# The highest score over the partitions: by a TensorE product and a VectorE maximum instead of a GpSimd reduction

## What was changed

The reduction on GpSimd and its semaphore go. TensorE multiplies the tops, broadcast along the columns as the stationary operand, with the identity, which puts all 128 tops on every partition (`spread_tops`, at s = 1 of an odd half and once at the start). VectorE takes the maximum of that block from PSUM (`score_peak`, at s = 4). The block lies in the last quarter of bank X1, which the turned rows of half G - 2 also use at s = 3, so TensorE waits there until the maximum is taken.

```diff
@@ -8,7 +8,6 @@
 ALU = mybir.AluOpType
 ACT = mybir.ActivationFunctionType
 AX = mybir.AxisListType
-RMAX = bass.bass_isa.ReduceOp.max
 F32 = mybir.dt.float32
 F32R = mybir.dt.float32r
 BF16 = mybir.dt.bfloat16
@@ -215,6 +214,7 @@
         EARLY = 4
         s_raw = X1[:, 256:256 + 2 * BT].rearrange("p (t s) -> p t s", s=2)
         rk = X1[:, 0:(HT + 1) * EXPERTS]
+        tops = X1[:, 3 * P:4 * P]
 
         inner = inner_matrices(t.plain)
         last_hi, last_lo = last_matrices(t.arena)
@@ -278,7 +278,7 @@
         std1_ready = sem("std1_ready")
         s_ready = sem("s_ready")
         norm = sem("norm")
-        peak_ready = sem("peak_ready")
+        tops_spread = sem("tops_spread")
         cols_ready = sem("cols_ready")
         r_turned = sem("r_turned")
         r_saved = sem("r_saved")
@@ -328,7 +328,7 @@
         pad_ready = sem("pad_ready")
         pads_saved = t.pads_saved
 
-        (N_RAW, N_RSTD, N_S12, N_TOP, N_REL, N_ROW0, N_ROW1, N_SCALE, N_MSCALE, N_BIAS, N_RT) = range(1, 12)
+        (N_RAW, N_RSTD, N_S12, N_TOP, N_PEAK, N_REL, N_ROW0, N_ROW1, N_SCALE, N_MSCALE, N_BIAS, N_RT) = range(1, 13)
         NORMS = N_RT
         C_BENT, C_COLW, C_FAINT, C_ROW = range(1, 5)
         COLS = C_ROW
@@ -551,10 +551,6 @@
             pool.affine_select(out=tri[:, :], in_=ones[:, :], compare_op=ALU.is_gt, fill=0.0, base=0,
                                pattern=[[1, P]], channel_multiplier=-1).then_inc(const_ready, 1)
 
-            def find_peak(b):
-                pool.wait_ge(norm, b * NORMS + N_TOP)
-                pool.partition_all_reduce(peak[:, :], top[:, :], P, RMAX).then_inc(peak_ready, 1)
-
             def scatter(g):
                 pool.wait_ge(route, (g + 1) * ROUTES)
                 for u in range(HT):
@@ -565,13 +561,10 @@
                             rows_of(n)[:, u % QUAD, :], None, bounds_check=LIST_ROWS - 1
                             ).then_inc(scattered[n % XRING], 16)
 
-            find_peak(0)
             with nc.allow_non_contiguous_dma(reason="biases, one number for each partition"):
                 pool.dma_start(t.bias_all[:, 0, :, :], A["b1"].rearrange("e (m p) -> p e m", p=P)).then_inc(biases_in, 16)
                 pool.dma_start(t.bias_all[:, 1, :, :], A["b2"].rearrange("e (m p) -> p e m", p=P)).then_inc(biases_in, 16)
             for G in range(HALVES):
-                if G % 2 == 1 and arriving(G) is not None:
-                    find_peak(arriving(G))
                 if exists(G - 3):
                     scatter(G - 3)
             pool.wait_ge(q_ready, STEPS)
@@ -684,6 +677,12 @@
                                      stop=(k == KF - 1), skip_group_check=True)
                 return done
 
+            def spread_tops(b):
+
+                pe.wait_ge(norm, b * NORMS + N_TOP)
+                pe.matmul(tops, top[:, 0:1].to_broadcast([P, P]), t.ident[:, :], start=True, stop=True,
+                          skip_group_check=True).then_inc(tops_spread, 1)
+
             def turn_rows_terms(b):
                 pe.wait_ge(cols_ready, b * COLS + C_ROW)
                 pe.transpose(X1[0:BT, P:2 * P], r_col[:, :], t.ident[:, :]).then_inc(r_turned, 1)
@@ -707,6 +706,7 @@
                     done.then_inc(s_ready, 1)
             pe.wait_ge(ident_ready, 1)
             pe.wait_ge(norm, N_RAW)
+            spread_tops(0)
             turn_rows_terms(0)
             pe.wait_ge(small_in, 64)
             pe.wait_ge(const_ready, 1)
@@ -718,7 +718,13 @@
                         step(G, s)
                     if s % 2 == 0 and exists(G - 1):
                         project(G - 1, s // 2)
+                    if s == 1 and G % 2 == 1 and bn is not None:
+                        if exists(G - 3):
+                            pe.wait_ge(turned_copied, (G - 3) * 2 + 2)
+                        spread_tops(bn)
                     if s == 3 and exists(G - 2):
+                        if G % 2 == 1 and bn is not None:
+                            pe.wait_ge(norm, bn * NORMS + N_PEAK)
                         turn_rows(G - 2, 0)
                     if s == 5 and exists(G - 2):
                         router_hidden(G - 2, 0)
@@ -1031,8 +1037,12 @@
                 after_norm(b, N_S12)
                 dve.tensor_reduce(top[:, :], s12[:, :, 1], AX.X, ALU.max).then_inc(norm, 1)
 
+            def score_peak(b):
+                dve.wait_ge(tops_spread, b + 1)
+                dve.tensor_reduce(peak[:, :], tops, AX.X, ALU.max).then_inc(norm, 1)
+
             def relative(b):
-                dve.wait_ge(peak_ready, b + 1)
+                after_norm(b, N_PEAK)
                 dve.tensor_scalar(rel[:, :], s12[:, :, 1], peak[:, 0:1], FLOOR, ALU.subtract, ALU.max).then_inc(norm, 1)
                 dve.tensor_scalar(row0[:, :], s12[:, :, 0], peak[:, 0:1], 1.0 - SLOPE, ALU.add, ALU.mult).then_inc(norm, 1)
 
@@ -1243,6 +1253,7 @@
             token_rstd(0)
             score(0)
             score_top(0)
+            score_peak(0)
             relative(0)
             row_bounded(0)
             convert(0)
@@ -1274,6 +1285,8 @@
                         token_rstd(bn)
                     if s == 2 and odd:
                         score_top(bn)
+                    if s == 4 and odd:
+                        score_peak(bn)
                     if s == 3 and exists(G - 2):
                         elu(G - 2, 1)
                     if s == 3 and exists(G - 3):
```

## The computation

```python
x = x + gnn(layernorm(x), adj, W, a)
x = x + ffn(layernorm(x), ...)          # 6 experts, top 2, three layers

def gnn(x, adj, W, a):
    h = jnp.matmul(x, W)
    s1 = jnp.einsum('bnf,f->bn', h, a1)
    s2 = jnp.einsum('bnf,f->bn', h, a2)
    e = leaky_relu(s1[:, :, None] + s2[:, None, :], negative_slope=0.2)
    attention = softmax(jnp.where(adj[None] > 0, e, NEG_BIG), axis=-1)
    return elu(jnp.matmul(attention, h))
```

## Baseline

| what | value |
|---|---|
| time, median of 3 runs | 1867.59 us |
| the profiled execution's own time / its span | 1868.32 us / 1866.3 us |
| TensorE (PE) busy | 1703.6 us, 91% |
| VectorE (DVE) busy | 1546.9 us, 83% |
| ScalarE (ACT) busy | 1261.3 us, 68% |
| GpSimd (POOL) busy | 787.3 us, 42% |
| TensorE's steps of the attention (L620) | 3072 products, 786.9 us |
| GpSimd's reductions (L556) | 8, median 318 ns |

### Its profile

How to read it: one execution, slowest core, us unless ns; L and a number is a source line. 1 busy time by engine, 2 the same in 40 slices (tenths; PEclk the granted TensorE clock), 3 DMA queues, 4 the chain that set the end, 5 groups by cost and what they waited for, 6 DMA issues and landing times. The chain is left out here.

```text
span 1866.3 us, 31081 instructions
## 1 busy us (share of the span) xinstructions
PE 1703.6 (91%) x8828; PEld 1406.8 (75%) x8829; DVE 1546.9 (83%) x3584; ACT 1261.3 (68%) x2098; POOL 787.3 (42%) x580
## 2 busy tenths in 40 slices
PE   3999999989989989899899983899999999999994
PEld 3777777768768768678678862788888888888883
DVE  5899789888788897887889876788888888888883
ACT  3357578567576576585677652677887878788783
POOL 1000004314303403412412456777767677676775
PEclk9999999999999999999999986999999999999997
DMA  7643324324324334234223246466666656565654
GB/s 244 221 147 102 113 69 142 122 78 152 123 91 134 125 100 143 99 108 142 91 100 105 80 164 226 127 120 102 122 102 109 117 98 125 98 125 94 115 91 48
DMA packets 156874, 224.56 MB, mean 120 GB/s; under 512 B 14448, under 2 KB 131824, under 8 KB 156784
## 3 DMA queue, kind: packets, MB, share of 16 engines
q1 hardware_dynamic: 104080, 152.64, 25.2%
q0 software_dynamic: 52704, 70.83, 21.5%
HBM read 131.53 MB, written 91.87 MB: 120 GB/s over the span
## 5 line engine op out<-in xcount | busy, mean ns | idle before, releaser
L620 PE MATMUL acc<-arena 128*128 128x512 f32 x3072 | 786.9, 408 | 66.1 <-DVE arena L996 62.2
L620 PEld LDWEIGHTS acc<-arena 128*128 128x128 f32 x3072 | 575.5, 191 | 221.8 <-DVE arena L996 73.2
L1696 POOL DMA_INDIRECT out<-bytes,token x280 | 466.0, 1664 | 203.4 <-issue 107.5
L563 POOL DMA_INDIRECT lists<-xrow,pos x224 | 275.8, 1231 | 616.5 <-DVE xrow L1211 551.5
L785 ACT ACTIVATE arena<-q,faint 128x1024 fp32r<-128x1024 f32 x256 | 294.5, 1150 | 238.1 <-DVE q L989 236.9
L989 DVE SCALAR_TENSOR_TENSOR q<-r_row,bent,bytes 128x1024 f32<-128x1024 f32 x256 | 325.8, 1273 | 2.4 <-DMA r_row<-row_terms 2.1
L996 DVE SCALAR_TENSOR_TENSOR arena<-q,faint,arena 128x1024 fp32r<-128x1024 f32 x256 | 326.6, 1276 | 0.0
L1777 ACT ACTIVATE relu<-ps_a,bias 128x512 f32<-128x512 f32 x280 | 193.2, 690 | 75.4 <-DVE bias L1818 39.2
L1851 DVE TENSOR_TENSOR a_lo<-relu,a_hi 128x512 fp32r<-128x512 f32 x280 | 192.6, 688 | 38.8 <-ACT a_hi L1779 31.0
L1779 ACT ACTIVATE a_hi<-ps_a,bias 128x512 fp32r<-128x512 f32 x280 | 191.7, 685 | 0.0
L1742 PE MATMUL ps_y<-arena,a_hi 128*128 x1120 | 182.2, 284 | 0.0
(11 more groups left out here) (230 smaller groups left out, 2439.9 us busy)
## 6 DMA issues: line engine op xcount, KB each, us to landing
bytes<-lists SPq DMA_DIRECT2D x70, 520.0 KB, 5.0
xbuf<-x SPq DMA_DIRECT2D x56, 512.0 KB, 4.0
xres<-x SPq DMA_DIRECT2D x32, 512.0 KB, 4.9
xrow<-adjT SPq DMA_DIRECT2D x32, 512.0 KB, 4.6
out<-xres SPq DMA_DIRECT2D x32, 512.0 KB, 3.0
xT_tok<-xT SPq DMA_DIRECT2D x56, 256.0 KB, 3.5
r_row<-row_terms SPq DMA_DIRECT2D x16, 512.0 KB, 4.4
out<-bytes,token POOLq DMA_INDIRECT x280
```

The costliest lines, as they stand in the source:

```text
L563: pool.indirect_dma_start(A["lists"], bass.IndirectOffsetOnAxis(ap=pos_of(g)[:, u, k:k + 1].bitcast(U32), axis=0), rows_of(n)[:, u % QUAD, ...
L620: done = pe.matmul(acc[a][:, :], gs[:, s, cols], ps[:, n % PRING, ins], start=(s == 0 and i == 0), stop=(s == SLOTS - 1 and i == 2), skip_ ...
L1696: pool.indirect_dma_start(A["out"], bass.IndirectOffsetOnAxis(ap=token[:, s, h, u:u + 1].bitcast(U32), axis=0), y[:, s, h, u, :], None, bo ...
```

## Expected

The prediction took TensorE to set the attention's pace, busy 128.69 of 137 us over one batch. Gaps 16.4 plus clock 2.5, less product 2.0 and start 0.4, gave 16.5 us off 1867.6: 1851 us, range 1845 to 1860.

## On the chip

Run time went down by 0.95%.

The median went from 1867.59 us (7 runs, 1864.42 to 1871.31) to 1847.85 us (7 runs, 1846.03 to 1858.35). The ratio is 0.9905, with a 95% interval of 0.9882 to 0.9928. It is estimated from the runs and is not the quotient of the two medians, which is 0.9894. The difference of the medians is 19.7 us. The profiled execution of the changed kernel spans 1847.3 us, 19.0 us less than the one before.

What follows compares the result with a forecast made beforehand.

Steps and rivals of the forecast that it cites:

- VectorE's wait is only charged after its lead is used up: Attention: TensorE's lead of stored terms covers part of VectorE's 5.06 us wait for the peak; TensorE then idles 3.27 us.
- Five gaps of 3.27 us, 16.4 us: TensorE's idle time before a step in five attention batches, from the late peak, would go: 16.4 us saved.
- 2.5 us of clock after the last gap: TensorE's 12 products after the last gap take 5.49 us, elsewhere 3.03, at a lower granted clock: another 2.5 us saved.
- The product, 2 us for seven batches: TensorE's added product of 128 columns per batch, estimated at 0.3 us each, would cost 2 us for seven batches.
- 0.4 us at the start: At the kernel's start, where the peak waited on nothing, the new path would cost some 0.4 us.
- The rival: TensorE, in order, waits for VectorE at the product and turned rows, 22 us, outdoing the gain: 1873 us; slower 0.04.

## Review

### Why the prediction was right

The prediction forecast 1851 us (1845 to 1860), 16.5 us faster. Measured were 1847.85 us, 19.7 us faster, with a ratio of 0.9905 and an interval of 0.9882 to 0.9928.

The main cause of the outcome is the peak's place in GpSimd's in-order queue. The change takes the peak out of it. From the fourth batch's peak on, the reduction stood behind 16 scatters. They took 24.2 us together and began only 8.1 us before the reduction's input was there. VectorE waited 5.06 us for it in five batches, and TensorE, which sets the pace of the attention, ran dry and lost 3.63 us each time, 18.2 us in all. This is shown from both sides. With the kernel before changed only so that the reduction, left on GpSimd, ran ahead of 12 of those scatters, the kernel took 1845.74 us against 1867.84 us. With TensorE's product and VectorE's maximum of the change kept, but VectorE made to wait for a 0.12 us memset at the old place in the queue, it took 1869.68 us. Between them, with the reduction on GpSimd behind 14 of the 16 scatters, it took 1850.77 us. The engine that reduces is not what matters. The memset's wait shows the queue: it was ready to run 16.1 us before it ran, right behind the last scatter. The Trainium skill, in "TensorE: Matmul & The Clock Gate", section "Architectural detail: the array is 16× 32×32, not 1× 128×128", calls the queue of each of GpSimd's Q7 cores strictly first in, first out. The traces agree.

Point by point:

- **VectorE's wait is only charged after its lead is used up.** The forecast took TensorE's gap, 3.27 us, not VectorE's 5.06 us. That holds: waits of 5.06 and 2.51 us, the second with the reduction two scatters earlier, left 3.27 and 0.71 us idle on TensorE, 1.8 us less in both. The price is higher than the idle time, though: from start to start TensorE lost 3.63 and 1.06 us, so the lead is worth 1.4 us.
- **Five gaps of 3.27 us, 16.4 us.** The right mechanism, sized a little small. From the start of the product before the gap (a projection) to the start of the step after it, it was 4.31 us with the gap and 0.68 us without, so 3.63 us a gap and 18.2 us in all. The idle time leaves out the overlap of the two records that the gap breaks, 0.36 us.
- **2.5 us of clock after the last gap.** In that batch it came: the step behind the gap took 3.09 us in place of 5.49, and the batch 5.36 us less, where the three before it took 3.3 to 3.9 less. But the term was read from one place, and the clock moved elsewhere too. In the first of the five batches the kernel after was granted 0.97 where the one before had 1.00, and that batch came out 0.66 us longer in spite of the gap that went; two of its steps took 4.25 and 4.58 us. They took 4.29 and 4.59 us also with the reduction on GpSimd and early in the queue, so the new product is not what slowed them. In the two batches before it, where VectorE had not waited for the peak, the clock rose from 0.98 and 0.99 to 1.00, and they came out 2.8 and 1.4 us shorter. These shifts largely cancel here; that they follow from the change was not shown.
- **The product, 2 us for seven batches.** Measured 0.26 us a batch, 1.8 us. The maximum, 0.27 us on VectorE, shows nowhere in TensorE's waits.
- **0.4 us at the start.** From the top to the first use of the peak it took 1.45 us, for 0.72 us in the kernel before. TensorE's turning of the row terms came 1.5 us later, partly since the raw scores came 1.2 us later in that execution; but TensorE's first step only moved from 44.45 to 44.93 us, as other work covered the rest. That is 0.5 us at most.
- **The rival, that TensorE waits in order for the top and for the peak (1873 us).** It did not come: the top was ready 6.2 us before TensorE's turn for it and the peak 4.7 us, against 6 and 4 forecast. TensorE waited for neither.

By the traces the five batches gave 15.4 us (18.2 from the gaps, less 1.3 for their products and some 1.5 net, 4.0 lost in the first, 2.0 gained in the last, which go with the clock, and 0.5 gained between), what lies before them 2.7 us, and what follows 1.0 us: 19.0 us of span. Of the 3.2 us between forecast and median, 1.8 are the gap's size. The rest is smaller than the interval of the ratio (13.4 to 22.0 us) can resolve, and which of the shifts outside the gaps recur from run to run was not shown.

### What to carry to other kernels

When a fast instruction's result is late, look at what stands ahead of it on its engine, not at the instruction: a reduction of 0.31 us held two engines up through its place behind 16 transfers that took 24.2 us together, of which 8.1 us had passed when its input came. Changing the order in that queue cost nothing and gave 1845.74 us, as good as the move to two other engines (1847.85 us), so try it first. The price of a wait is read on the engine that sets the pace, from one instruction's start to the next with and without the gap, and only what goes beyond the feeder's lead counts there. Here waits of 2.51 and 5.06 us cost TensorE 1.06 and 3.63 us, which puts the lead at 1.4 us; a wait shorter than that was not tried.

### What the hardware showed

- GpSimd's reduction over the partitions took 0.31 us right behind other work on GpSimd, and 1.31 us in most cases where GpSimd had stood idle for the top before it (median 1310 ns with the peak early in the queue, 318 ns in the kernel before). The Trainium skill, in "GPSIMD Engine Reference", section "Engine selection", points to GpSimd for a reduction along the partitions. For one number in each, this case's runs find GpSimd as good as TensorE's product and VectorE's maximum, 1845.74 and 1847.85 us.
- A gap of about the same length did not always cost the same. Behind the five gaps of 3.27 us before, the next 12 products took 3.03 to 3.06 us four times and 5.49 us once. With the memset in the queue, behind gaps of 3.00 to 3.15 us, they took 4.3 to 4.6 us four times and 3.03 us once. In the block of 5.49 us the granted clock was 0.50 (929.3 to 934.5 us), the lower of the two levels, 1.2 GHz. What decides whether it falls was not looked into.
- TensorE's clock also fell once in most batches away from such a gap. In the kernel before, the block of 12 products at 466.47 us took 4.59 us in place of 3.01, at a granted clock of 0.62; right ahead of it TensorE had run narrow products, of 2, 6, 42 and 48 columns (463.62 to 466.47 us). Slow blocks of 4.25 to 5.5 us are in all five traces, not always in the same batches.
